# ScalarE takes over the upper halves of the split weights from GpSimd, and TensorE loads a block's weight offset one block ahead

**Trace summary.** One profiled execution on the slowest core, in us unless ns is written; L12 is line 12 of the kernel. 1 busy time (PEld: TensorE's weight loads), 2 busy tenths in 40 slices (PEclk: granted clock), 3 DMA queues, 4 the chain that ended last, 5 costly groups with the idle time before them and its releaser, 6 DMA issues.

```text
span 554.1 us, 9140 instructions
## 1 busy us (share of the span) xinstructions
PE 381.2 (69%) x3252; PEld 263.4 (48%) x3252; DVE 350.1 (63%) x886; ACT 197.2 (36%) x397; POOL 236.5 (43%) x215
## 2 busy tenths in 40 slices
PE   1465988969997886104999999920066585585687
PEld 1344656756675665102666666620023452453555
DVE  5986678757676653864333333307869779769753
ACT  4013434434455354300333333310026245245252
POOL 4959869497765232254697221037042040010000
PEclk9979899999999898656999999975569789798799
DMA  6686473664633000510343122011001000000000
GB/s 225 208 262 226 140 234 127 212 192 152 211 108 120 2 21 20 171 39 17 97 144 100 56 63 60 31 57 55 21 1 38 0 20 1 1 20 1 1 20 20
DMA packets 39675, 48.40 MB, mean 87 GB/s; under 512 B 3056, under 2 KB 31600, under 8 KB 39632
## 3 DMA queue, kind: packets, MB, share of 16 engines
q1 hardware_dynamic: 37760, 42.70, 24.2%
q0 software_dynamic: 1872, 5.11, 3.5%
HBM read 34.31 MB, written 13.50 MB: 86 GB/s over the span
## 4 chain that ended last, share of the span: by engine, by line
PE 40%; DVE 31%; POOL 11%; DMA 6%; issue 5%; ACT 4%; SPq 1%; DVEq 0%; POOLq 0%
POOL we L549 4%; PE dve_b L1432 3%; DMA stage<-in_weights 3%; DVE we L1352 3%; DVE we L1300 3%; DVE nmx L949 2%; PE act_b L1432 2%; POOL we L546 2%; POOL stage L547 2%; DVE work L931 2%; DMA stack_rows<-misc 2%; PE turn_b L1707 2%; PE act_b L1718 2%; PE act_b L1720 2%; PE act_b L1719 2%
## 5 line engine op out<-in xcount | busy, mean ns | idle before, releaser
L949 DVE TENSOR_REDUCE nmx<-dve_b 128x2 bf16<-128x512 f32 (+1 forms) x96 | 59.9, 679 | 4.8 <-PE dve_b L1462 4.5
L1461 PE MATMUL dve_b<-region 128*128 128x128 f16 (+1 forms) x256 | 41.1, 270 | 25.9 <-DVE nmx L949 14.8
L707 ACT ACTIVATE probs<-act_b 128x512 f32<-128x512 f32 x96 | 50.5, 604 | 22.9 <-PE act_b L1491 22.9
L652 POOL TENSOR_TENSOR krstd<-kvar,const 128x2 f32<-128x2 f32 x8 | 5.6, 705 | 117.9 <-DVE kvar L1313 103.3
L549 POOL TENSOR_TENSOR we<-stage,we 128x1024 f16<-128x1024 f32 x24 | 51.0, 2127 | 2.0
L629 POOL DMA_INDIRECT vcols<-token_rows,index x23 | 23.4, 1017 | 53.7 <-PE turn_b L1684 30.2
L1218 DVE TENSOR_TENSOR probs<-turn_b,probs 128x512 f16<-128x512 f32 x23 | 15.9, 691 | 36.0 <-ACT probs L813 36.0
L1461 PEld LDWEIGHTS dve_b<-region 128*128 128x128 f16 x256 | 21.0, 104 | 36.8 <-DVE nmx L949 20.4
L1487 PE MATMUL act_b<-region 128*128 128x256 f16 (+1 forms) x128 | 37.6, 334 | 0.4 <-ACT probs L707 0.4
L1489 PE MATMUL act_b<-nmR,pick 128*128 128x256 bf16 (+1 forms) x256 | 37.8, 250 | 0.0
L546 POOL TENSOR_SCALAR we<-stage 128x1024 f16<-128x1024 f32 x24 | 26.0, 1081 | 22.6 <-DMA stage<-in_weights 22.6
(11 more groups left out here) (245 smaller groups left out, 1119.3 us busy)
## 6 DMA issues: line engine op xcount, KB each, us to landing
stage<-in_weights SPq DMA_DIRECT2D x24, 512.0 KB, 5.0
stage<-in_weights SPq DMA_DIRECT2D x11, 384.0 KB, 3.6
stack_rows<-misc SPq DMA_DIRECT2D x8, 512.0 KB, 3.2
stack_rows<-misc SPq DMA_DIRECT2D x16, 256.0 KB, 3.7
region<-stack_rows SPq DMA_DIRECT2D x16, 256.0 KB, 2.8
region<-stack_rows SPq DMA_DIRECT2D x32, 128.0 KB, 3.2
expert_rows<-probs SPq DMA_DIRECT2D x23, 128.0 KB, 1.9
xres<-in_x SPq DMA_DIRECT2D x4, 256.0 KB, 7.4
```

What stands on the lines that cost most here:

```text
L707: act.activation(probs[:, k % 6, :], act_b(name)[:], ACT.Exp, scale=SCORE_DOWN).then_inc(act_used.sem, 1)
L949: dve.tensor_reduce(nmx[h][:, t, h0:h0 + nh], dve_b(name)[:].rearrange("p (h n) -> p h n", h=nh), X, ALU.max, negate=True).then_inc(dve_us ...
L1461: pe.matmul(bank[:, i, :], qbd_[:, hp, ab, t * P:(t + 1) * P], kst_[:, hp, 0:keys], start=(i == 0), stop=False, skip_group_check=True)
```

**Old kernel.**

| what | before |
|---|---|
| median of three runs | 556.29 us |
| profiled execution | 555.89 us, span 554.1 us |
| TensorE, VectorE, ScalarE, GpSimd busy | 69%, 63%, 36%, 43% of the span |
| attention slots | to about 203 us |
| routing of tokens, then the 23 blocks | to 255 us, then to about 366 us |
| GpSimd, upper half of a 128x1024 unit (L546) | 1081 ns, 24 times |
| GpSimd, second and third step of a unit (L547, L549) | 977 ns (over all sizes) and 2127 ns |
| ScalarE, 128x1024 activation (L832) | 1057 ns |
| TensorE, from 270 to 350 us | busy 80.00 of 80 us, granted clock 1.00 |
| first gather of token rows (L629), issued | 241.17 us; gathers land 3.2 us (median) from issue |

**Task.**

```python
x = x + cross_attention(layernorm(x), ctx, ctx)         # 16 heads, causal
x = x + ffn(layernorm(x))                               # holds a second causal attention (Wq, Wk, Wv, Wo)
                                                        # and a mixture of 8 experts, top 2, INTER = 512:
#   y = einsum(Wd, silu(Wg x) * (Wu x)) for the chosen experts, weighted by the softmax of their logits
x = x + wkv_scan(layernorm(x), ctx)
x = x + moe(layernorm(x))                               # 8 routed experts, top 2, and a shared one
```

**Modification.** For all 27 units of the first mixture and the attention, ScalarE writes the upper half (`weight_highs`), and GpSimd waits for it and then does the two other steps. ScalarE has fixed places in its program for this: a slot's second unit behind `probabilities(m, 0)`, its third behind `probabilities(m, 1)` and `unnormalised(m, 0)`, its fourth (slots 0 to 4) between `probabilities(m, 2)` and `probabilities(m, 3)`, and the next slot's first unit behind `unnormalised(m, 1)`. At each it waits until the unit has landed. The nine units of the last layer stay wholly on GpSimd. On TensorE, the 23 offsets were all loaded ahead of the first block; now the first is, and each further one behind the up product of the block ahead.

```diff
@@ GpSimd
                 pool.wait_ge(staged[u % STAGES], 16 * (u // STAGES + 1))
-                step(pool.tensor_scalar(high, s, W_UP, 0.0, ALU.mult, ALU.add))
+                if u < E_UNITS:
+                    pool.wait_ge(w_high, u + 1)
+                else:
+                    step(pool.tensor_scalar(high, s, W_UP, 0.0, ALU.mult, ALU.add))
                 step(pool.tensor_scalar(s, s, W_UP, 0.0, ALU.mult, ALU.add))
                 wait_step()
                 pool.tensor_tensor(low, s, high, ALU.subtract).then_inc(w_ready, 1)
@@ ScalarE
+            unit = 0
+
+            def weight_highs(n=1):
+
+                nonlocal unit
+                for u in range(unit, min(unit + n, E_UNITS)):
+                    kind, c, cols = UNITS[u]
+                    act.wait_ge(staged[u % STAGES], 16 * (u // STAGES + 1))
+                    act.activation(w_at[kind][0][:, c:c + cols], stage[u % STAGES][:, 0:cols], ACT.Copy, scale=W_UP).then_inc(w_high, 1)
+                    unit = u + 1
...
+                rest = UNITS_OF[s] - 1 if s >= 0 else UNITS_OF[s]
                 if m is not None:
                     probabilities(m, 0)
                 if p is not None and p >= BATCH:
                     second_values(p)
+                if rest > 0:
+                    weight_highs()
                 if w is not None:
                     square(w)
...
                 if m is not None:
                     probabilities(m, 1)
                     unnormalised(m, 0)
+                if rest > 1:
+                    weight_highs()
                 if w is not None:
                     upper_rows(w)
                 if m is not None:
                     probabilities(m, 2)
+                if rest > 2:
+                    weight_highs()
+                if m is not None:
                     probabilities(m, 3)
                 if w is not None:
                     turned_rows(w)
                 if m is not None:
                     unnormalised(m, 1)
+                if s < LAST and UNITS_OF[s + 1]:
+                    weight_highs()
@@ TensorE
-            regs = [pe.value_load(offset[0:1, k:k + 1], min_val=0, max_val=(EXPERTS - 1) * 3 * E0) for k in range(BLOCKS)]
+            def weights_of_block(k):
+                return pe.value_load(offset[0:1, k:k + 1], min_val=0, max_val=(EXPERTS - 1) * 3 * E0)
+
+            regs = {0: weights_of_block(0)}
             for k in range(2):
                 turn_block(k)
             for k in range(BLOCKS + 1):
...
                     gate_up(act_b, f"G{k}", k, 0, regs[k])
                     gate_up(dve_b, f"U{k}", k, E0, regs[k])
+                    if k + 1 < BLOCKS:
+                        regs[k + 1] = weights_of_block(k + 1)
                 if k + 2 < BLOCKS:
                     turn_block(k + 2)
```

More of the change, by code:

```diff
@@ L383, in kernel_body @@
         staged = [sem(f"staged{s}") for s in range(STAGES)]
+        w_high = sem("w_high")
         w_ready = sem("w_ready")
```

**Effect.** The kernel now needs 1.7% more time.

The kernel after takes 567.5 us (median of four runs, 561.57 to 574.89) against 556.34 us for the kernel before (555.67 to 556.49), measured with it. The ratio is 1.0167, with a 95% interval of 1.0085 to 1.025, so the change makes the kernel slower, by 1 to 2.5%. Ratios leave out a run over 1.5% above the fastest of its kernel, here the one of 574.89 us. The profiled execution took 566.24 us (span 564.4), 10.35 us more than that of before.

What follows compares the result with a forecast made beforehand. The prediction took delays from ScalarE's waits for late units to add up along the attention, against an earlier start of the blocks: 556.3 - 10 + 13 = 559.3 us, predicted as 559 us, range 549 to 568.

Steps and rivals of the forecast that it cites:

- the loss that I set at 13 us: Attention: delays of about 14 us from ScalarE's waits, of which slot 1 gives back 1.
- ScalarE waits for a weight unit ahead of its last exponentials: Attention, slots 2, 3 and 4: exponentials start 4.1, 7.4 and 2.7 us later; delays add up to about 14 us.
- the gain at the blocks: Start of the blocks: with one offset load ahead, the first block starts near 245 us, about 10 us earlier.
- Queued matmuls hide the offset loads: Block loop on TensorE: the 22 other loads stand behind twelve matmuls still queued, so they count nothing.
- The rival, that each load would hold TensorE up: Block loop: each offset load drains TensorE, 22 times 0.67 us, giving about 574 us; no chance given.
- GpSimd's lighter load: Attention: 1.04 us less per unit on GpSimd, worth at most some 2 us, in slot 1.
- The rival of 545 to 547 us: Attention: late units land earlier and slots have slack for ScalarE's wait, so it is even or gains 2 us; no chance given.

Runs made afterwards that it cites:

- the old attention: The change's TensorE part alone against the kernel before, GpSimd writing both halves as before; 552.07 us, ratio 0.9898, in the second series.

**Why the prediction held, and which of its terms was mis-sized.**

**The whole.** I forecast 559 us (549 to 568) and slower; the kernel took 567.5 us against 556.3, a ratio of 1.0167 (1.0085 to 1.025). That is near the upper end of the range, because a gain that I set at 10 us came to 4.0; the loss that I set at 13 us came to 14.1.

**Main cause, shown: ScalarE waits for a weight unit ahead of its last exponentials.** The prediction took, for slots 2, 3 and 4 of the attention, the time at which the slot's fourth weight unit landed in the old trace, put ScalarE's 1.05 us on it, compared it with the start of the exponentials that now stand behind it, and read delays of 4.1, 7.4 and 2.7 us, 14 us in all. In the trace of after, the starts of the slots behind them move back by 3.9, then another 8.2, then another 2.2 us, and the first gather, at the attention's end, by 14.1 us. In a second series, ScalarE's part of the change alone took 573.79 us, 1.0316 of before there, with the first gather at 257.91 us. In that series the whole change with ScalarE's work kept in place and only this wait taken away took 544.78 us, 0.9765 of before, with that gather at 236.94 us, 21.0 us earlier. With the fourth unit's upper half put behind the outputs instead, it took 546.44 us, 0.9808 of before, with the gather at 238.08 us. The chain of waits is a loop: the stack is written late, the unit is loaded behind the stack reads, the exponentials wait for it, and the next slot's stack is later still.

That the delay came so near the forecast is in part luck. In the second series ScalarE's part moved the first gather by 18.7 us (257.91 against 239.17 with the old attention), and at the starts of the slots behind 2, 3 and 4 the two traces are 5.8, 12.9 and 20.4 us apart, where the first series had 3.9, 12.0 and 14.2. One old trace gave the mechanism and the rough size, not the 14 us to within one.

**Mis-sized term: the gain at the blocks.** The forecast let the first block start about 10 us earlier, once 22 of the 23 offset loads are out of its way, and took all 10 off the kernel's time. The start was right: TensorE's first transpose follows the first gather by 3.93 us instead of 13.77, 9.8 us saved. But 5.8 us were lost again on the way to the last block's silu, of which the forecast had nothing:
- 0.9 us up to the first silu, where block 1's rows, which in before had long landed, hold TensorE up by 1.05 us;
- 3.0 us in the first interval between blocks (8.10 instead of 5.05). VectorE, which there computes small tables of routing weights and places for the results, ended them 3.85 us behind the first silu instead of 2.25: two of its small instructions took 0.80 and 1.48 us beside GpSimd's splits, where they took 0.15 and 0.17 in before. And TensorE idled for 2.3 us instead of 1.6, after which block 1's first seven products (of twelve) started 0.43 us apart at a granted clock of 0.50, where they started 0.22 apart at 1.00 in before; six of them stand ahead of the silu, about 1.3 us;
- 0.2, 0.95 and 0.77 us at later blocks, the last two where a gather had not landed. GpSimd splits a unit ahead of each of these gathers and waits for the unit to land, for 5.81, 1.50 and 0.59 us in after. Without such a wait its gathers follow each other by 4.50 to 4.57 us and a block takes 4.56, so lost time is hardly caught up. In before GpSimd waited 4.92 us for a unit too, and no block was late: TensorE's 10 idle us had let the gathers run ahead.

With TensorE's part of the change alone, and two gathers put ahead of GpSimd's splits, the stretch from the first gather to the last silu fell from 114.8 to 109.4 us (118.3 in before), so 8.9 us of the 10 were there to be had. In it no later block is late, and the first interval is 5.30 us instead of 8.13: VectorE's tables ended 1.5 us sooner behind the first silu, and block 1 had a granted clock of 1.00. That one edit moved both, so the share of each in the first interval is read from traces and was not tried by itself.

These rows of after show the first interval: the silu of block 0 and of block 1 on ScalarE, the table work on VectorE and GpSimd's splits:

```profile
261.65 1.64 POOL L553 TENSOR_TENSOR region<-stage,region 128x768 f16<-128x768 f32 x1
...
261.81 1.50 DVE L1139 TENSOR_SCALAR step_e<-nblk 128x7 f32<-128x7 f32 x1
...
264.02 0.60 ACT L832 ACTIVATE probs<-act_b 128x512 f32<-128x512 f32 x1 [16.26 <-PE act_b L1724]
...
265.37 0.80 DVE L1049 TENSOR_SCALAR den<-gap 128x2 f32<-128x2 f32 x1
...
266.22 1.64 POOL L553 TENSOR_TENSOR region<-stage,region 128x768 f16<-128x768 f32 x1
...
266.40 1.48 DVE L1053 TENSOR_SCALAR cw<-den 128x2 f32<-128x2 f32 x1
...
268.69 0.82 PE L1732 MATMUL turn_b<-const,probs 128*128 128x128 f32 x4 [2.34 <-DVE probs L1239]
...
272.12 0.60 ACT L832 ACTIVATE probs<-act_b 128x512 f32<-128x512 f32 x1 [1.96 <-PE act_b L1724]
```

And the windows of after, where the last columns are the granted clock, the DMA share and GB/s; the seven slower products of block 1 begin in the second:

```profile
core 0: us, PE busy (x) PEld busy (x) DVE busy (x) ACT busy (x) POOL busy (x), PEclk, DMA share, GB/s
264.00:269.00 5.00, 2.66 (x13) 1.23 (x12) 4.77 (x8) 0.60 (x1) 4.74 (x5) 0.84 0.09 26
269.00:272.00 3.00, 3.00 (x10) 1.26 (x9) 0.69 (x1) 0.60 (x1) 2.89 (x4) 0.50 0.19 44
```

A late unit and the late gather behind it, on GpSimd and on TensorE in after:

```profile
285.34 0.83 POOL L550 TENSOR_SCALAR region<-stage 128x768 f16<-128x768 f32 x1 [1.50 <-DMA stage<-in_weights]
...
288.84 1.00 POOL L633 DMA_INDIRECT vcols<-token_rows,index  x1
...
292.61 0.38 PE L1709 MATMUL turn_b<-identh,vcols 128*128 128x128 f16 x4 [0.78 <-DMA vcols<-token_rows,index]
```

**Queued matmuls hide the offset loads: held.** The forecast put the 22 loads in the loop at nothing, since twelve matmuls stand queued ahead of each. The block interval is 4.56 us in before and after, wherever no gather is late. The rival, that each load would hold TensorE up, 22 times 0.67 us and 574 us in all, did not come about. The Trainium skill ("Advanced Engine Details and Errata", Engine Queue Depths) gives TensorE a queue of 64, against 8 for ScalarE, VectorE and GpSimd; the unchanged 4.56 us agrees with it, but no run here measures the depth.

**GpSimd's lighter load, worth at most some 2 us: not contradicted.** Without the late wait the first gather comes at 236.94 us, and at 238.08 with the fourth unit moved: 4.2 and 3.1 us ahead of before in the first series, but 2.2 and 1.1 us ahead of the old attention in their own. Before spread by 8 us over seven runs there, so single traces don't settle so small a gain. The rival of 545 to 547 us, in which the late units cost nothing, was the kernel without the cause: the two runs with the wait gone or moved took 544.8 and 546.4 us, in the second series.

**What to carry to other kernels.**

Before an in-order engine takes over work, look up when that work's input lands in the old trace, and compare it with the start of the next instruction on the engine: here that gave delays of 4, 7 and 3 us in three slots, for work of 1.05 us each. Put such work where its input has landed, behind what the next stage waits for. When a long idle stretch is removed, ask which producers it had let run ahead; here one whose period equals the consumer's (4.50 to 4.57 us against 4.56) did not win its lead back.

**What the runs showed of the hardware.**

- Reading a value from SBUF to a register of TensorE took about 0.68 us each when 23 stood in a row (15.6 us from the end of the offsets' write at 239.38 us to the first transpose at 254.94, taking this stretch for theirs), and nothing that can be seen behind twelve queued matmuls (4.56 us a block with and without them).
- A VectorE instruction on 128x7 or 128x2 values took 1.50 and 1.48 us in after, beside a GpSimd `tensor_tensor`, and 0.17 us each in before; both began under 0.2 us behind the GpSimd instruction and ended within 0.03 us of it (263.31 against 263.29, 267.88 against 267.86). The Trainium skill ("SBUF — State Buffer", SBUF: two separate sides) calls the pair of ports that VectorE and GpSimd share "an exclusive lock, not a bandwidth split", which the one that starts first holds for its whole instruction; these rows agree. It states this for VectorE instructions in a two-port mode or with two inputs in SBUF, and no row shows the mode.
- The kernel before spread by 0.15% over four runs in the first series, and after by 2.3% over four. In the second series before itself spread by 1.5% over seven runs, and the kernel with the fourth unit moved by 0.6% over four. Why is left open.
